# The first expert's weight split moved ahead of the scatter of the rows, in a kernel of a graph layer and a mixture of experts

## The edit

The sync engine now loads row tiles 0 to 4, then the rest of expert 0's weights, then row tiles 5 to 9, then expert 1's weights; before, all ten row tiles came ahead of the experts. GpSimd splits expert 0's weights ahead of the scatter and not behind it. Its last piece of expert 0 no longer waits for the first load of expert 1 and for the end of the second shared half; that wait now stands by itself behind the scatter.

```diff
                 pieces(range(RAWS), SHARED * PIECES, a["gWg"][0], a["gWu"][0], a["gWd"][0])
-                for t in range(T):
-                    q = t % SPREADS
-                    if t == 0:
-                        for b in range(2):
-                            sp.wait_ge(xh_stored[b], 16 * (T // 2))
-                        sp.wait_ge(x1_stored, 16 * T)
-                        sp.wait_ge(logits_ready, T)
-                    if t >= SPREADS:
-                        sp.wait_ge(spread_done[q], 16 * CHOSEN * (t // SPREADS))
-                    sp.dma_start(spread[q], xh_dram[t * P:(t + 1) * P, :]).then_inc(spread_in[q], 16)
                 for b in range(2):
-                    load_expert(b, b, [a[n][b] for n in names], (1 + b) * T, b == 0)
+                    sp.wait_ge(xh_stored[b], 16 * (T // 2))
+                sp.wait_ge(x1_stored, 16 * T)
+                sp.wait_ge(logits_ready, T)
+
+                def spread_rows(tiles):
+                    for t in tiles:
+                        q = t % SPREADS
+                        if t >= SPREADS:
+                            sp.wait_ge(spread_done[q], 16 * CHOSEN * (t // SPREADS))
+                        sp.dma_start(spread[q], xh_dram[t * P:(t + 1) * P, :]).then_inc(spread_in[q], 16)
+
+                spread_rows(range(SPREADS))
+                load_expert(0, 0, [a[n][0] for n in names], T, True)
+                spread_rows(range(SPREADS, T))
+                load_expert(1, 1, [a[n][1] for n in names], 2 * T)
...
                 cut_pieces(1, transfers(1), 1, 1)
 
+                def end_of(e):
+                    return pool.value_load(ends_i[0:1, ds(e, 1)], min_val=0, max_val=TILES)
+
+                pool.wait_ge(raw_in[0], transfers(SHARED)[0])
+                pool.wait_ge(up_ready, T)
+                cut_pieces(0, transfers(SHARED), SHARED, 2, T)
+
                 pool.wait_ge(list_ready, 1)
...
-                def end_of(e):
-                    return pool.value_load(ends_i[0:1, ds(e, 1)], min_val=0, max_val=TILES)
-
-                pool.wait_ge(raw_in[0], transfers(SHARED)[0])
-                pool.wait_ge(up_ready, T)
-                cut_pieces(0, transfers(SHARED), SHARED, 2, T, (transfers(SHARED + 1)[0], 2 * T))
+                pool.wait_ge(raw_in[0], transfers(SHARED + 1)[0])
+                pool.wait_ge(up_ready, 2 * T)
                 cut_pieces(1, transfers(SHARED + 1), SHARED + 1, 2, 2 * T,
                            (transfers(SHARED + 2)[0], end_of(0) + V0))
```

## What the kernel has to compute

```python
edge_index = jnp.stack([src, dst])
x = x + _L0_gnn_ref(_layernorm(x), edge_index, ...)        # two attention passes over 20000+ edges, then a projection
x = x + _L0_ffn_ref(_layernorm(x, axis=-1)[None], ...)[0]

def _forward(x3, ...):                                     # H = 768, I = 384, E = 16 experts, 4 chosen, 2 shared
    x = x3.reshape(-1, H)
    idx, w = _route(x, router_w, router_b, corr_bias)      # 4 of 16 experts for each row, with weights
    c = (jax.nn.one_hot(idx, E, dtype=w.dtype) * w[..., None]).sum(1)
    h = jax.nn.silu(jnp.einsum('th,ehi->tei', x, gWg) + gbg) * (jnp.einsum('th,ehi->tei', x, gWu) + gbu)
    out_e = jnp.einsum('tei,eih->teh', h, gWd) + gbd
    moe_out = jnp.einsum('te,teh->th', c, out_e)
    hs = jax.nn.silu(x @ sWg + sbg) * (x @ sWu + sbu)
    shared = hs @ sWd + sbd
    return (moe_out + shared).reshape(orig_shape)
```

## Baseline

| what | value |
|---|---|
| median of 3 runs | 1602.66 us (1594.0 to 1603.06) |
| the profiled execution's own time | 1588.8 us |
| its span | 1587.1 us |
| TensorE busy | 1277.6 us (81%) |
| GpSimd busy | 620.8 us (39%) |
| TensorE waiting for `w_lo` (L1289), 860 to 1540 us | 50.7 us in 7 waits, longest 26.0 us |
| that longest wait ends at | 1026.00 us |
| granted TensorE clock, 880 to 1000 us | 1.00 |
| data moved, 880 to 900 and 900 to 920 us | 402 and 415 GB/s |
| idle time of GpSimd before 1005.39 us | 13.33 us, ended by a load into `raw` |

### Profiler output for the unedited kernel

The page is one execution under the profiler, slowest core; times in us unless marked ns, Lnnn a source line. Parts: engine busy times, 40 slices in busy tenths (PEclk is TensorE's granted clock), DMA queues, the critical chain, the costliest instruction groups (busy, mean ns, idle before and its releaser), DMA issues. The chain is left out here.

```text
span 1587.1 us, 23986 instructions
## 1 busy us (share of the span) xinstructions
PE 1277.6 (81%) x6922; PEld 1129.4 (71%) x6923; DVE 941.2 (59%) x1759; ACT 448.7 (28%) x795; POOL 620.8 (39%) x532
## 2 busy tenths in 40 slices
PE   2688889949998348788687999387889999999980
PEld 1244445649998347568687999387889999999980
DVE  8977778868884769554566444143444444444445
ACT  8555550046662048121011111011111111111110
POOL 4212110000000000480001766589888781665885
PEclk8599999979999759888899999699999999999995
DMA  7045550021000010583123985666766663554558
GB/s 257 1 170 224 206 196 0 1 87 33 33 0 1 3 67 1 183 288 136 66 90 133 399 312 190 236 225 211 217 214 228 214 217 116 181 178 155 182 160 316
DMA packets 102917, 243.21 MB, mean 153 GB/s; under 512 B 12827, under 2 KB 48147, under 8 KB 102100
## 3 DMA queue, kind: packets, MB, share of 16 engines
q1 hardware_dynamic: 57796, 104.20, 20.6%
q10 hardware_dynamic: 38672, 106.97, 18.6%
q0 software_dynamic: 6400, 31.46, 5.7%
HBM read 156.80 MB, written 85.78 MB: 153 GB/s over the span
## 5 line engine op out<-in xcount | busy, mean ns | idle before, releaser
L1289 POOL TENSOR_TENSOR w_lo<-raw,w_hi 128x768 fp32r<-128x768 f32 x162 | 298.9, 1845 | 178.7 <-PE banks L1447 97.0
L1447 PE MATMUL banks<-w_hi,x_hi 128*128 (+1 forms) x828 | 298.3, 360 | 50.7 <-POOL w_lo L1289 50.7
L1447 PE MATMUL banks<-w_lo,x_hi 128*128 (+1 forms) x828 | 285.1, 344 | 0.0
L1447 PE MATMUL banks<-w_hi,x_lo 128*128 (+1 forms) x828 | 284.8, 344 | 0.0
L1577 ACT CAST x_hi<-banks 128x384 fp32r<-128x384 f32 x140 | 67.1, 480 | 687.4 <-PE banks L1434 210.6
L728 PE MATMUL ps_o<-h,weights 128*128 x1200 | 189.5, 320 | 49.6 <-DVE weights L807 44.2
L728 PEld LDWEIGHTS ps_o<-h,weights 128*128 128x128 f32 x1200 | 185.0, 198 | 54.1 <-issue 54.1
L1447 PEld LDWEIGHTS banks<-w_hi,x_hi 128*128 128x128 f32 x828 | 162.4, 196 | 52.3 <-issue 52.3
L1447 PEld LDWEIGHTS banks<-w_lo,x_hi 128*128 128x128 f32 x828 | 162.5, 196 | 0.0
L1447 PEld LDWEIGHTS banks<-w_hi,x_lo 128*128 128x128 f32 x828 | 161.4, 195 | 0.0
L1243 POOL MEMSET inner<- 1x128 f32 x2 | 0.3, 198 | 402.7 <-POOLq L625 402.7
(11 more groups left out here) (224 smaller groups left out, 2030.5 us busy)
## 6 DMA issues: line engine op xcount, KB each, us to landing
list_dram<-h ACTq DMA_DIRECT2D x5, 4608.0 KB, 13.5
x_row<-list_dram ACTq DMA_DIRECT2D x52, 384.0 KB, 3.7
raw<-in_gWg SPq DMA_DIRECT2D x96, 192.0 KB, 2.6
raw<-in_gWu SPq DMA_DIRECT2D x96, 192.0 KB, 3.3
raw<-in_gWd SPq DMA_DIRECT2D x48, 384.0 KB, 3.2
y_dram<-y ACTq DMA_DIRECT2D x48, 384.0 KB, 2.9
y_dram<-h ACTq DMA_DIRECT2D x5, 1536.0 KB, 16.9
z_t<-shift_dram SPq DMA_DIRECT2D x6, 1280.0 KB, 6.4
```

The source lines that it names most:

```text
L1289: nc.gpsimd.tensor_tensor(w_lo[:, b, q * D:(q + 1) * D], r, hi.bitcast(F32), ALU.subtract).then_inc(piece_cut, 1)
L1447: last = nc.tensor.matmul(ps[:, 0:I], rows[b][:, k, :], piece(buffer, w, k, which * I, I), start=(k == 0 and m == 0), stop=(k == KD - 1 an ...
```

## Expected

TensorE was taken to set the pace between 880 and 1000 us, then to wait for split weights. Saving 3.6 us on GpSimd's chain and losing 2.5 us to a stall gave about -1 us: 1601 us, 1592 to 1610 in 8 of 10.

## Timing with the edit

The edit cost 1.2% of the run time.

The changed kernel takes 1618.34 us (median of 4 runs, 1616.4 to 1624.73) against 1599.42 us for the kernel before in the same comparison: a ratio of 1.0125, 95% interval 1.0098 to 1.0151. It is slower by about 20 us (1.25% of 1599 us; the two medians lie 18.9 us apart, and the ratio of the comparison is not exactly their quotient).

What follows compares the result with a forecast made beforehand.

Steps and rivals of the forecast that it cites:

- GpSimd can start when ten up-projections are done, is held at the sixth piece, and ends the split 10 us after the down-projection.: GpSimd's first-expert split: starts about 852.5 us, held until about 873 us, ends near 883 us, where the scatter begins.
- GpSimd is idle there, so the split is free.: GpSimd from about 852.5 us: idle before the change, so the sum charged nothing for splitting the first expert there.
- the sentence on the slower side: Last rows land after 14.3 us, stalling 8 us or more, and the split slows VectorE's routing plan: about 1610 us.
- ScalarE's wait for the scatter costs 2.5 us.: ScalarE before the step at 938.64 us: rows land near 942.5 us by the median 8.7 us, stalling some 2.5 us.
- the 1.5 us of TensorE's work in hand: TensorE at ScalarE's wait for the scatter: about 1.5 us of work still in hand, within the 2.5 us stall estimate.
- The wait moves what is behind it, and nothing more.: Behind ScalarE's wait for the scatter: the stall of some 2.5 us moves everything behind it; no further cost was counted.
- 3.6 us come off GpSimd's chain to the third expert.: GpSimd's chain to the third expert: leftover piece (1.85 us) and load wait (1.79 us) go, 3.6 us off the end.
- The leftover piece: GpSimd's piece behind the wait for TensorE ahead of the second expert's split: 1.85 us, forecast to go away.
- without an idle row between 880 and 1000 us: TensorE around the change: sets the pace with no idle row, in steps of about 10.4 us.

## Review

### Why the prediction was wrong

The main cause: the early split costs the path twice and gives it nothing. It slows the end of VectorE's routing plan, for which TensorE waits (7.9 us), and it pushes the scatter so far back that ScalarE, and with it TensorE, waits for the last scattered rows (9.5 us, and 2.3 us of slower clock behind that). The forecast was 1601 us, about 1 us faster; measured were 1618.34 against 1599.42 us, about 20 us slower by the ratio. The times below are of one profiled execution of each kernel.

- *GpSimd can start when ten up-projections are done, is held at the sixth piece, and ends the split 10 us after the down-projection.* Right in its mechanism: it started 0.13 us after VectorE's add of the tenth up-projection (864.88 against 864.75 us), was held 11.40 us, and began the scatter 10.4 us after it went on (892.90 to 903.31 us). That was 38.6 us behind the add and not some 30.5 us as forecast (852.5 to 883 us), as the down-projection that it waited for stood behind the slowed plan.
- *GpSimd is idle there, so the split is free.* This step failed: that VectorE would be slowed stood only in the sentence on the slower side, at no price of its own. A VectorE add of two SBUF tensors took 2.48 us beside the split and 0.96 us without it; a small instruction with two such inputs 1.90 for 0.32 us. The plan, here the stretch from VectorE's add of the tenth up-projection to its next `x_lo`, took 18.2 us for 10.3. TensorE was waiting for this plan before the change too (4.38 us), so all of the 7.9 us counts. With the kernel before left as it was and GpSimd made to split pieces it did not need during the plan, the plan took 19.2 us and the kernel 0.56% longer (0.3 to 0.83%), about 9 us. The Trainium skill, "SBUF — State Buffer", section "Who interferes with whom", states that a VectorE instruction with two SBUF inputs contends with a GpSimd instruction that reads SBUF, and one with at most one such input does not (outside some faster modes). The trace agrees: the add with one input from PSUM stayed at 0.96 us and the reductions at 0.32 us in the same stretch.
- *ScalarE's wait for the scatter costs 2.5 us.* The mechanism was right, the size was not: 9.5 us. The failed term is the landing. The sum added the median landing of 8.7 us to the last issue (a median that counts ScalarE's loads out of the lists too; the scatter's own was 9.4 us); a wait for all 40 transfers ends with the last of them, and that one took the longest, 15.7 us (issued at 953.64, landed at 969.38 us, 0.25 us ahead of ScalarE's step 16). In the kernel before, too, the last one took the longest, 14.3 us, and the last eight 11.8 to 14.3 us. 15.7 instead of 8.7 is 7 us. That 2.5 and 7 make just 9.5 is in part luck: the scatter began 8.1 us later behind the add than forecast and ScalarE came to step 16 9.3 us later, which nearly cancel, and the 1.5 us of TensorE's work in hand that the sum took off do not show (TensorE stood idle for 10.43 us).
- *The wait moves what is behind it, and nothing more.* It did more: TensorE's granted clock fell from 1.00 (2.4 GHz) to 0.50 (1.2 GHz) while it stood idle for 10.43 us, and was 0.50 until about 976 us, 5 us into step 16, and 1.00 again from 978 us. The kernel before had 1.00 throughout step 16. ScalarE's loads of steps 16 and 17 stood 12.7 us apart for 10.4: 2.3 us.
- *3.6 us come off GpSimd's chain to the third expert.* None did: from VectorE's add of the twentieth up-projection, for which GpSimd waits in both kernels, to TensorE's first product of the third expert it took 61.7 us (998.22 to 1059.95 us), and 61.2 us before (964.81 to 1026.00 us). The leftover piece is gone, but GpSimd went on 0.98 us behind that add where it was 0.14 us (999.20 and 964.95 us; why is not shown), the waits for loads in the second expert's split are now 2.34 and 1.20 us in place of one of 1.79 us, and the 13.4 us wait for the third expert's first load stayed.

The forecast also read TensorE as without an idle row between 880 and 1000 us before; there are three, of 0.19 to 0.72 us, which changes nothing in the sum.

The terms: 7.9 (plan), 1.4 us by which ScalarE's steps lag between the plan and step 16 (its last store ahead of step 16 stands 94.6 us behind VectorE's add of the tenth up-projection, 85.3 before, of which 7.9 is the plan; what makes this lag is not shown), 9.5 (scatter) and 2.3 (clock) make 21.1 of the 21.2 us by which the add of the twentieth up-projection moved away from that of the tenth. With the 0.5 us that GpSimd's chain behind it grew, this is the 21.8 us by which the stage from the tenth add to the third expert grew.

The two causes were also taken apart in the changed order. With the split held back until the plan was done, the plan took 10.3 us again, but the wait for the scatter grew to 17.2 us, and the kernel was 1.08% (0.76 to 1.4%) slower than before. With only five pieces ahead of the scatter and four behind it, the plan stayed slow (17.6 us), the wait for the scatter was gone, and the kernel was 0.33% (0.13 to 0.52%) slower. So the order of the scatter and the last four pieces carries the larger part of the loss. With both edits 0.29% was left (-0.02 to 0.59%), with 4.0 us of wait for the scatter in its trace; whether the new order of the loads costs a little beside that stays open.

### What to carry to other kernels

An idle engine is not a free one: before work is moved into GpSimd's idle time, look at what VectorE does then with two inputs in SBUF, and whether another engine waits for it; here 10.3 us of VectorE's work became 18.2 us. Before work is put ahead of a group of transfers, find the wait that counts the last of them, and measure the slack by the landing of that one (here the longest, 15.7 us), not by the median. And ask what the work behind the moved one was waiting for: here the next expert's split could not start before TensorE freed its slot, so ending the first split early bought nothing.

### What was not expected of the hardware

How much a short instruction loses: a VectorE instruction on 160 values to a partition went from 0.32 us to as much as 1.90 us. It stood still for one of GpSimd's subtractions: the four that took longest (1.51 to 1.90 us) each began 0.10 to 0.48 us behind the start of one and ended 0.17 to 0.19 us behind its end. For example, GpSimd's subtraction ran from 873.31 to 875.11 us, and VectorE's instruction from 873.41 to 875.29 us. GpSimd lost less: the two kinds of instruction of its split in that stretch took 0.84 to 1.54 us for 0.83, and 1.80 to 2.03 us for 1.80.
